# Moving eight self-attention row maxima per item out of the steps that also take a cross-attention maximum

## The edit

The self maxima of an item keep their order and number. Eight steps in which a cross maximum is due (36, 38, 40, 43, 46, 50, 53, 55) take no self maximum any more; eight steps between 14 and 32 take two. The second one of a step is put behind the cross-attention and feed-forward work of that step, in the programs of TensorE and VectorE alike. The split and the turning of the maxima stay at their steps.

```diff
+        A_AT = {}
+        for p in list(range(A_FROM, POINTS)) + list(range(A_FROM)):
+            if p not in A_NONE:
+                A_AT[p, False] = len(A_AT)
+            if p in A_TWICE:
+                A_AT[p, True] = len(A_AT)
+        assert len(A_AT) == 64
+
-        def maxima_at(s, p):
+        def maxima_at(s, p, second=False):
 
-            n, a = (s + 1, p - A_FROM) if p >= A_FROM else (s, 64 - A_FROM + p)
-            return (n, a) if item(n)[0] else (None, None)
+            n = s + 1 if p >= A_FROM else s
+            return (n, A_AT[p, second]) if item(n)[0] and (p, second) in A_AT else (None, None)
...
+                    n, a = maxima_at(s, p, True)
+                    if n is not None:
+                        maxima_of(n, a)
                     if l3:
                         if p == 53:
...
+                    n, a = maxima_at(s, p, True)
+                    if n is not None:
+                        maximum_of(n, a)
                     if l3:
                         k = order2("front", n3)
...
 A_FROM = 12
+A_TWICE = (14, 17, 20, 23, 26, 28, 30, 32)
+A_NONE = (36, 38, 40, 43, 46, 50, 53, 55)
 M_PARTS = (44, 12)
 M_TURN = (47, 17)
 XA_AT = (35, 36, 37, 38, 39, 40, 41, 43, 45, 46, 49, 50, 52, 53, 54, 55)
```

## The program it belongs to

```python
x_norm = modulate(_ln(x), shift, scale)
q, k, v = split(x_norm @ W_qkv)                      # 16 heads of 8
a = softmax(where(mask, q @ k.T * scale, min))       # 512 x 512 per head; only layer 1 is masked
x = x + gate * ((a @ v) @ W_out)
qc, kc, vc = _ln(x) @ W_q, ctx @ W_k, ctx @ W_v
x = x + gate2 * (softmax(qc @ kc.T * scale) @ vc) @ W_cout   # 512 x 77 per head
x = x + gate3 * (gelu(_ln(x) @ W1 + b1) @ W2 + b2)
```

## Where the time went without the edit

| what | before |
|---|---|
| median of 3 runs | 1813.98 us (1808.78 to 1820.41) |
| the profiled execution, its own time | 1812.47 us |
| its span in the trace | 1810.7 us |
| TensorE matmul busy (PE) | 1412.2 us, 78% |
| VectorE busy (DVE) | 1134.3 us, 63% |
| ScalarE busy (ACT) | 927.8 us, 51% |
| GpSimd busy (POOL) | 533.4 us, 29% |
| granted TensorE clock, mean | 0.849 of full speed |

### One profiled run, no edit

How to read it: one execution, slowest core, us unless ns; L and a number is a source line. 1 busy time by engine, 2 the same in 40 slices (tenths; PEclk the granted TensorE clock), 3 DMA queues, 4 the chain that set the end, 5 groups by cost and what they waited for, 6 DMA issues and landing times.

```text
span 1810.7 us, 29502 instructions
## 1 busy us (share of the span) xinstructions
PE 1412.2 (78%) x10550; PEld 620.0 (34%) x10550; DVE 1134.3 (63%) x4007; ACT 927.8 (51%) x1711; POOL 533.4 (29%) x678
## 2 busy tenths in 40 slices
PE   4546676766653799999999999999999998998655
PEld 3334454533320233333333333333333333333212
DVE  1568686857633878767667677777677777652221
ACT  0215353545510165566666666666666666676422
POOL 3144342322446314132323232323232324101100
PEclk9665556568765699999999999999999999999766
DMA  6252212010001011111111121211121212101100
GB/s 210 39 77 29 33 24 32 3 18 1 1 0 53 26 22 41 19 43 19 38 23 39 23 38 23 39 23 39 23 39 23 39 23 39 23 10 27 17 13 6
DMA packets 61858, 56.90 MB, mean 31 GB/s; under 512 B 26051, under 2 KB 56899, under 8 KB 61144
## 3 DMA queue, kind: packets, MB, share of 16 engines
q1 hardware_dynamic: 46208, 35.10, 11.0%
q0 software_dynamic: 14400, 15.66, 4.7%
q10 hardware_dynamic: 1104, 4.26, 0.7%
HBM read 9.06 MB, written 1.05 MB: 6 GB/s over the span
## 4 chain that ended last, share of the span: by engine, by line
PE 41%; DVE 10%; issue 8%; ACT 6%; POOL 5%; DMA 3%; SPq 1%; POOLq 0%; DVEq 0%
PE PS L953 37%; PE PS L1013 4%; DMA room<-room 3%; DVE minus_max L1644 3%; ACT hidden L733 2%; POOL room L673 2%; DVE cross_minus_max L1820 1%; DVE out_normed L1624 1%; ACT probs L726 1%; DVE ctx_keys_stacked L1641 1%; ACT x_normed L714 1%; POOL x_normed L607 1%; POOL room L611 1%; ACT h_channels L714 1%; DVE stats L1612 1%
## 5 line engine op out<-in xcount | busy, mean ns | idle before, releaser
L726 ACT ACTIVATE probs<-PS 128x512 f32<-128x512 f32 x768 | 450.1, 595 | 333.3 <-PE PS L953 327.4
L1644 DVE TENSOR_REDUCE minus_max<-PS 128x1 f32<-128x512 f32 x512 | 347.3, 687 | 201.5 <-PE PS L953 199.2
L953 PE MATMUL PS<-room 128*128 128x512 bf16 (+1 forms) x776 | 286.1, 383 | 5.3 <-DVE minus_max L1644 4.0
L953 PE MATMUL PS<-probs,values 128*32 128x256 f32 (+1 forms) x4096 | 275.0, 366 | 1.2 <-ACT probs L790 1.2
L513 POOL TENSOR_TENSOR rstd<-ve,minus_half 128x4 f32<-128x4 f32 x48 | 49.3, 1027 | 762.3 <-DVE ve L1619 762.0
L1641 DVE CUSTOM_DVE_ANT_0 ctx_keys_stacked<-PS,self_bias 128x512 bf16<-128x512 f32 x256 | 172.2, 689 | 87.3 <-PE PS L953 84.7
L733 ACT ACTIVATE hidden<-PS 77x512 f32<-77x512 f32 x192 | 114.0, 594 | 78.1 <-PE PS L953 77.6
L953 PEld LDWEIGHTS PS<-probs,values 128*32 128x32 f32 (+1 forms) x4096 | 85.9, 119 | 149.5 <-issue 94.5
L953 PE MATMUL PS<-ctx_keys_stacked,room 128*128 128x154 bf16 (+1 forms) x640 | 74.2, 241 | 66.5 <-DVE cross_minus_max L1820 30.9
L953 PE MATMUL PS<-k_stacked,q_stacked 48*64 48x64 bf16 (+1 forms) x704 | 92.5, 287 | 38.8 <-issue 14.8
L953 PEld LDWEIGHTS PS<-room 128*128 128x128 bf16 (+1 forms) x776 | 78.2, 103 | 118.4 <-ACT probs L726 39.1
(11 more groups left out here) (212 smaller groups left out, 2349.6 us busy)
## 6 DMA issues: line engine op xcount, KB each, us to landing
k_stacked<-qk_parts POOLq DMA_DIRECT2D x144, 32.0 KB, 3.1
room<-qk_parts SPq DMA_DIRECT2D x144, 32.0 KB
room<-qk_parts POOLq DMA_DIRECT2D x144, 32.0 KB, 3.3
room<-room SPq DMA_DIRECT2D x72, 64.0 KB
room<-room POOLq DMA_DIRECT2D x72, 64.0 KB, 4.8
weights<-in_wpack ACTq DMA_DIRECT2D x1, 3200.0 KB
q_stacked<-qk_parts SPq DMA_DIRECT2D x48, 64.0 KB
k_stacked<-qk_parts SPq DMA_DIRECT2D x48, 64.0 KB
```

The costliest lines, as they stand in the source:

```text
L726: a_.activation(GP[:, 4 * (grp % 2) + p % 4, :], PS[:, BANK_B[p % 2], :], ACT.Exp).then_inc(S["b_exp"], 1)
L953: return t_.matmul(o, a, m, start=start, stop=stop, **kw)
L1644: v.tensor_reduce(mneg[:, t, 2 * j + i:2 * j + i + 1], PS[:, BANK_A[a % 2], :], AX.X, ALU.max, negate=True).then_inc(S["a_used"], 1)
```

## Measured

The edit cost 1.5% of the run time.

The kernel became slower: 1839.96 us (median, 1838.14 to 1845.56) against 1813.22 us, a ratio of 1.0146, 95% interval [1.0119, 1.0172]. The profiled execution took 1840.33 us, its span is 1838.5 us. TensorE's busy time is what it was (1405.6 us against 1412.2; some matmul records are missing from a trace), VectorE's too (1136.2 against 1134.3): the 27 us are waiting. In what follows a *double* is a step with two self maxima, and the *cross stretch* is made of the steps 35 to 55, in which the cross maxima are taken.

What follows compares the result with a forecast made beforehand. It took TensorE to bound the kernel, busy 81.2 of 89.9 us per slot. Net 2 + 1 - 1 = 2 us per slot over ten slots gave 20 us, to 1794 us, 8 times in 10 within 1773 to 1816.

Steps and rivals of the forecast that it cites:

- the cost of the doubles, 1.7 us per slot: Steps 14 to 32, two self maxima each: 8 x 0.21 us of matmul issue come back there, about 1 us hidden, plus 1 us charged.
- 1.7 us of matmul issue: TensorE: 8 x 0.21 us per slot leaves the cross stretch and comes back between steps 14 and 32.
- 1 us for layer norms delayed by VectorE: Early stretch: VectorE gets 8 x 0.69 us more where layer norms must pass through it; 1 us per slot charged.
- 2 us of stalls saved: Cross stretch: in eight of sixteen steps the cross maximum no longer queues behind a self maximum, saving 2 us per slot.
- The strongest way to a slower kernel: Early stretch: busy VectorE delays layer norms and cross queries' DMA over 4 us per slot, about 1834 us; slower by over 1%: 0.12.
- part of what the doubles cost hides in the wait for the DMA that opens the cross stretch: Five of eight doubles lie behind the cross query projection; about 1 us hides in TensorE's DMA wait of 1.5 us per slot.

## Review

### Why the prediction was wrong

The forecast was 1794 us, 20 us faster; the kernel takes 1839.96 us, 26.7 us more than before. Per slot the forecast had the steps with cross maxima (35 to 55, the cross stretch) give back 3.7 us and the steps with two self maxima (the doubles, 14 to 32) cost 1.7 us. Tried one by one, the first gave back 0.8 us and the second cost 3.6 us in the later slots.

**The main cause of the slowdown: two PSUM banks for three products in a row.** The self maxima use two PSUM banks in turn. Where a step takes two of them, the first one of the next step is the third in a row and needs the bank of the first again. In the double of step 20 only one other product stands between, so that the third could follow about 0.65 us after the first (an estimate: three products at the 0.21 to 0.23 us from one start to the next that the trace shows). The bank is free only after product, reduction and signal, 1.17 us later, and TensorE, whose next product in the program this is, stands idle 0.36 us. After 720 us the kernel before has 7 such waits of 0.35 or 0.36 us, the changed kernel 29.

With the doubles alone added to the kernel before, it took 1844.0 us, 31 us more. With the reduction of the first of the three cut to 64 columns, the third product followed after 0.70 us and the kernel took 1822.95 us; with the second reduction cut instead, it still followed after 1.17 us and the kernel took 1836.3 us. So of the 31 us, 7.7 go when the second reduction is short and 21 when the first is, with the same matmuls and the same sum of reductions in both. The 10 us that are left in the better one were not taken apart; eight more reductions a slot on VectorE alone cost 4.7 us. From 720 us on, the recorded waits of TensorE's matmuls for a self maximum rose with the change from 7.9 us in 23 waits to 24.8 us in 71. No run gave the self maxima a third bank.

The Trainium skill bears on this: on the page "PSUM — Partial Sum Buffer", section "PSUM bank collisions raise a hardware error", it says that a TensorE write and a VectorE read may not meet in one bank (and quadrant), and that semaphores have to keep them apart. The trace agrees in what it can show: the third product starts 0.06 us after the first reduction has ended. No run here let them meet.

**Step that failed first: the cost of the doubles, 1.7 us per slot.** The forecast put down 1.7 us of matmul issue, of which 1 us hides, and 1 us for layer norms delayed by VectorE. The stretch from step 19 to step 35 alone grew by 3.4 us. Eight more reductions on VectorE alone, at the same steps, made the kernel 4.7 us slower (1817.72 against 1813.04 us), about 0.5 us per slot; the load as such was even overrated. What the forecast left out, and so put at nothing, was the wait for a bank: the code states how many there are (two), and it never set them against the order of the products.

**Step that failed second: "2 us of stalls saved" in the cross stretch, beside 1.7 us of issue.** Leaving out the eight self maxima of that stretch altogether, with nothing moved elsewhere, shortened it by 0.77 us of 32.0, and the kernel in ten slots by 12.2 us, of which some 2.5 us are chance. The forecast read the waits of weight loads and matmuls for a cross maximum as time that a self maximum ahead of it had caused. But the cross maxima go round in one bank, and this circle of product, reduction and next product has a length without any self maximum. In the changed kernel, at 1133 us, the self maximum of step 37, the cross maximum of step 37 and that of step 38, which has no self maximum before it:

```profile
1132.59 0.69 DVE L1655 TENSOR_REDUCE minus_max<-PS 128x1 f32<-128x512 f32 x1 [0.39 <-PE PS L961]
1133.40 0.48 DVE L1831 TENSOR_REDUCE cross_minus_max<-PS 128x4 f32<-128x308 f32 x1
1134.29 0.48 DVE L1831 TENSOR_REDUCE cross_minus_max<-PS 128x4 f32<-128x308 f32 x1 [0.41 <-PE PS L961]
```

From 1133.40 to 1134.29, 0.89 us pass with VectorE idle 0.41 us: it waits for TensorE, and TensorE for it. In the kernel before, with a self maximum between:

```profile
1120.07 0.47 DVE L1820 TENSOR_REDUCE cross_minus_max<-PS 128x4 f32<-128x308 f32 x1
1120.45 0.68 DVE L1644 TENSOR_REDUCE minus_max<-PS 128x1 f32<-128x512 f32 x1
1121.05 0.47 DVE L1820 TENSOR_REDUCE cross_minus_max<-PS 128x4 f32<-128x308 f32 x1
```

That is 0.98 us. The self maximum cost 0.1 us there, not its 0.69, because it ran in time that the circle left free. Over the whole traces, 58 pairs of neighbouring cross maxima of the changed kernel with nothing between them lie 0.87 to 0.89 us apart, and none closer; before, with a self maximum between, 33 lie at 0.98 or 0.99 us, 10 at 1.04 us, and none closer. Even these tenths mostly did not last: with the eight maxima left out, the cross maximum after each such step stood where it would have stood anyway, except after steps 40 and 50, which gave 0.44 and 0.37 us and with that all of the 0.8 us. Why these two steps keep theirs stays open. The recorded waits of matmuls for cross maxima rose over the whole run from 30.9 to 49.4 us; the kernel with VectorE's load alone, which has TensorE's program of before and as many matmuls missing from its trace, shows 38.5 us, so that some 8 us of the rise may be the record's.

**The strongest way to a slower kernel** that the prediction named came to 1834 us, close to the time measured, but by layer norms that VectorE's load delays. With eight reductions added on VectorE alone, VectorE as busy as with the doubles (18.93 against 18.97 us from step 19 to 35) and TensorE's program unchanged, this stretch took 21.73 us and not 24.35. The number was near by luck, the mechanism wrong.

**What was right:** that part of what the doubles cost hides in the wait for the DMA that opens the cross stretch. After 720 us this wait fell from 31.2 us (13 times) to 18.3 us (5 times), by 1.3 us per slot where the forecast had 1 us. That the change would have cost so much more without it was not tried.

**What was not seen:** the first slots. While item 0's self maxima run, VectorE does nothing else, each two of them take 1.40 us, and the granted clock is 0.57 (560 to 606 us). The splitting of item 0's first maxima into bf16 parts, at step 44, now stands behind 37 of these reductions instead of 33 and begins at 606.81 us instead of 603.52; four more of them are 2.8 us, the rest was there before the first. By step 19 of the slot after it, 5.8 us are lost. That this is the cause was read from the two traces and not tried by itself.

About 2 us of the 26.7 stay without a run of their own: 5.8 us of the first slots and 18.8 us from the two halves of the change make about 25. That is less than single runs of the kernel before differ (1808.78 to 1820.41 us).

### What to carry to other kernels

Before a producer's work is bunched, compare the time from one use of a bank to its next with the time of the whole circle (product, reduction, signal): here an estimated 0.65 us against 1.17 us. A producer can pay for this while the consumer is idle for a good part of the time: 80 bunches cost 31 us here, of which 21 went when the reduction at the head of each was made short. A wait that names an instruction doesn't say that what stands before this instruction is to blame: where one buffer goes round between two engines, the circle has a length of its own, and work in its gaps can cost next to nothing. So look for the length of the circle without the work (0.87 to 0.89 us here, 0.98 to 1.04 with it) before booking the work's length (0.69 us) as a gain, and ask whether the next step would pass the gain on.

### What the runs showed of the hardware

Reductions of 128 x 512 out of PSUM that follow each other on VectorE start 0.60 us apart, though each is shown as 0.69 us long: three in a row take 1.89 us. A cut from 512 to 64 columns shortened one from 0.69 to 0.22 or 0.23 us, and the time from the first to the third of three products in a row by the same amount, from 1.17 to 0.70 us. The other 0.47 us, which the shorter reduction left as they were, are 0.42 us from the start of the product to that of the reduction and 0.05 us from its end to the next product in the bank.
